# Entry of a sampled attention: positions in quarters on two queues, and the branch ahead of turning, distances and hats

### What is the reference?

```python
off = einsum('bqd,ed->bqe', Qp, Woff) + boff            # 16 heads x 5 positions
loc_x = mod(ref + off + loc, sign_lens)
ix = ((loc_x / (key_len - 1) * 2 - 1 + 1) * key_len - 1) / 2
x0 = floor(ix); dx = ix - x0; i0 = x0; i1 = x0 + 1
sk = 0.5 * ((1 - dx) * gather_pad0(Kh, i0) + dx * gather_pad0(Kh, i1))
sv = 0.5 * ((1 - dx) * gather_pad0(Vh, i0) + dx * gather_pad0(Vh, i1))
attn = softmax(einsum('bhqd,bhqkd->bhqk', Qh / sqrt(HD), sk))
ctx = einsum('bhqk,bhqkd->bhqd', attn, sv)
x = x + ctx @ Wo.T + bo
```

### What does the change do?

The positions are worked out and stored in four quarters of two tiles instead of two halves of four; every quarter has a semaphore of its own for its stores. The first quarter's four stores and four loads are shared between SyncE's queue and ScalarE's; SyncE then issues stores one quarter ahead of the loads. Splitting, turning, distances and hats of the first batches move from ahead of the branch into its near side, on GpSimd, TensorE and ScalarE. TensorE's order ahead of the branch becomes scores of batch 0, then the count over four quarters. The waits of the general side are adapted.

```diff
@@ -40,6 +40,8 @@
 CG = H // HG
+NQ = 4
+QT = TT // NQ
 WIN = 48
@@ -178,7 +180,7 @@
         ctxoT = sb("ctxoT", [P, T])
-        okc = sb("okc", [P, NH])
+        okc = sb("okc", [P, NQ])
@@ -268,7 +270,7 @@
-        s_ok, s_okn, s_flag, s_xst, s_xb = sem("ok"), sem("okn"), sem("flag"), sem("xst"), [sem(f"xb{k}") for k in range(4)]
+        s_ok, s_okn, s_flag, s_xst, s_xb = sem("ok"), sem("okn"), sem("flag"), [sem(f"xst{k}") for k in range(NQ)], [sem(f"xb{k}") for k in range(NQ)]
@@ -353,6 +355,23 @@
             return (len(MATS[0]) * E if layer else 0) + n * e + (n if part == DOWN else n - 1)
+
+        def store_positions(eng, k, groups):
+
+            ts = slice(QT * k, QT * (k + 1))
+            eng.wait_ge(s_pos, k + 1)
+            for c in groups:
+                eng.dma_start(xpos[c].rearrange("(i p) r -> p i r", p=P)[:, ts, :],
+                              xq[:, ts, c * HG * NK:(c + 1) * HG * NK]).then_inc(s_xst[k], 16)
+
+        def load_positions(eng, k, groups):
+
+            n = NBLK // NQ
+            eng.wait_ge(s_xst[k], 16 * CG)
+            for c in groups:
+                eng.dma_start(xb[c * P // CG:(c + 1) * P // CG, k * n:(k + 1) * n, :],
+                              bass.AP(xpos.tensor, c * T * HG * NK + k * n * QB * HG * NK,
+                                      [[NK, P // CG], [QB * HG * NK, n], [1, NK]])).then_inc(s_xb[k], 16)
@@ -392,19 +411,14 @@
-            n = NBLK // 4
-            for h in range(NH):
-                sp.wait_ge(s_pos, h + 1)
-                ts = slice(NTH * h, NTH * (h + 1))
-                for c in range(CG):
-                    sp.dma_start(xpos[c].rearrange("(i p) r -> p i r", p=P)[:, ts, :],
-                                 xq[:, ts, c * HG * NK:(c + 1) * HG * NK]).then_inc(s_xst, 16)
-                sp.wait_ge(s_xst, 16 * CG * (h + 1))
-                for k in range(2 * h, 2 * h + 2):
-                    for c in range(CG):
-                        sp.dma_start(xb[c * P // CG:(c + 1) * P // CG, k * n:(k + 1) * n, :],
-                                     bass.AP(xpos.tensor, c * T * HG * NK + k * n * QB * HG * NK,
-                                             [[NK, P // CG], [QB * HG * NK, n], [1, NK]])).then_inc(s_xb[k], 16)
+            store_positions(sp, 0, range(CG // 2))
+            store_positions(sp, 1, range(CG))
+            load_positions(sp, 0, range(CG // 2))
+            store_positions(sp, 2, range(CG))
+            load_positions(sp, 1, range(CG))
+            store_positions(sp, 3, range(CG))
+            load_positions(sp, 2, range(CG))
+            load_positions(sp, 3, range(CG))
             sp.wait_ge(s_flag, 1)
...
@@ -545,14 +559,15 @@
-            split_positions(0)
-            split_positions(1)
             pool.wait_ge(s_flag, 1)
             with pool.If(near == 1):
+                split_positions(0)
+                split_positions(1)
                 for g in range(NBATCH):
                     if g == 0:
-                        pool.wait_ge(s_xst, 16 * NH * CG)
+                        for k in range(NQ):
+                            pool.wait_ge(s_xst[k], 16 * CG)
                     if g in (1, 2):
@@ -774,15 +789,17 @@
             queries(0, range(HG))
-            turned_positions(0)
-            distances(0)
-            hats(0)
-            distances(1)
-            turned_positions(1)
-            hats(1)
+            store_positions(act, 0, range(CG // 2, CG))
+            load_positions(act, 0, range(CG // 2, CG))
             act.wait_ge(s_flag, 1)
             with act.If(near == 1):
+                turned_positions(0)
+                distances(0)
+                hats(0)
+                distances(1)
+                turned_positions(1)
+                hats(1)
                 for g in range(NBATCH + 2):
@@ -1116,23 +1133,24 @@
-            def positions(h):
-
-                ts = slice(NTH * h, NTH * (h + 1))
-                ht, ha, hy, hc, hr, hv = (half_tiles(ap, h) for ap in pos)
+            def positions(k):
+
+                ts = slice(QT * k, QT * (k + 1))
+                ht, ha, hy, hc, hr, hv = (ap[:, k * QT * HK:(k + 1) * QT * HK] for ap in pos)
                 def tiles(ap):
-                    return ap.rearrange("p (i j) -> p i j", i=NTH)
+                    return ap.rearrange("p (i j) -> p i j", i=QT)
                 def all_tiles(ap):
-                    return ap.unsqueeze(1).to_broadcast([P, NTH, HK])
-
-
+                    return ap.unsqueeze(1).to_broadcast([P, QT, HK])
+
+
+                h, at = k // 2, k % 2 * QT * HK
                 dve.wait_ge(s_off, h + 1)
-                link(dve.tensor_tensor(tiles(ht), ps[:, h, 0:NTH * HK].rearrange("p (i j) -> p i j", i=NTH),
+                link(dve.tensor_tensor(tiles(ht), ps[:, h, at:at + QT * HK].rearrange("p (i j) -> p i j", i=QT),
                                        all_tiles(la("boff")), ALU.add))
                 link(dve.tensor_tensor(tiles(ht), tiles(ht), all_tiles(la("point")), ALU.add))
-                link(dve.tensor_tensor(tiles(ht), tiles(ht), la("token")[:, ts].unsqueeze(2).to_broadcast([P, NTH, HK]), ALU.add))
+                link(dve.tensor_tensor(tiles(ht), tiles(ht), la("token")[:, ts].unsqueeze(2).to_broadcast([P, QT, HK]), ALU.add))
@@ -1142,14 +1160,14 @@
                 link(dve.scalar_tensor_tensor(out=hv, in0=hy, scalar=-0.5, in1=hc, op0=ALU.add, op1=ALU.add))
-                dve.tensor_tensor(tiles(hv), tiles(hv), la("base")[:, ts].unsqueeze(2).to_broadcast([P, NTH, HK]),
+                dve.tensor_tensor(tiles(hv), tiles(hv), la("base")[:, ts].unsqueeze(2).to_broadcast([P, QT, HK]),
                                   ALU.subtract).then_inc(s_pos, 1)
                 link(dve.tensor_scalar(ha, hr, 0.0, None, ALU.is_ge))
-                dve.wait_ge(s_pos, h + 1)
+                dve.wait_ge(s_pos, k + 1)
                 link(dve.scalar_tensor_tensor(out=hc, in0=hv, scalar=float(WIN - 1), in1=hc, op0=ALU.is_le, op1=ALU.mult))
-                dve.tensor_reduce(okc[:, h:h + 1], hc, X, ALU.add).then_inc(s_ok, 1)
+                dve.tensor_reduce(okc[:, k:k + 1], hc, X, ALU.add).then_inc(s_ok, 1)
...
@@ -1343,8 +1362,8 @@
-            for h in range(NH):
-                positions(h)
+            for k in range(NQ):
+                positions(k)
             link(dve.tensor_tensor(xres[:], xres[:], la("bo").unsqueeze(1).to_broadcast([P, TT, D]), ALU.add))
@@ -1672,7 +1691,7 @@
-                    pe.wait_ge(s_pos, g + 1)
+                    pe.wait_ge(s_pos, 2 * (g + 1))
                 if g >= 2:
@@ -1714,14 +1733,10 @@
-            turn_positions(0)
             scores(0)
-            distances(0)
-            distances(1)
-            turn_positions(1)
-            for h in range(NH):
-                pe.wait_ge(s_ok, h + 1)
-                last = pe.matmul(ps[0:1, 7, 0:1], okc[:, h:h + 1], ea("one"), start=(h == 0), stop=(h == NH - 1))
+            for k in range(NQ):
+                pe.wait_ge(s_ok, k + 1)
+                last = pe.matmul(ps[0:1, 7, 0:1], okc[:, k:k + 1], ea("one"), start=(k == 0), stop=(k == NQ - 1))
             last.then_inc(s_okn, 1)
@@ -1747,6 +1762,10 @@
+                turn_positions(0)
+                distances(0)
+                distances(1)
+                turn_positions(1)
                 scores(1)
@@ -1764,8 +1783,6 @@
             with pe.Else():
-                pe.wait_ge(s_xts, 2)
-                pe.wait_ge(s_abs, 2 * PIECES)
                 for i in range(TT):
```

More of the change, by code:

```diff
@@ L420, in _ @@
                 sp.wait_ge(s_qb, HG)
-                sp.wait_ge(s_hat, 2)
+                sp.wait_ge(s_picks, 1)
                 for k in range(4):
@@ L1249, in general_path @@
                 dve.wait_ge(s_qb, HG)
-                dve.wait_ge(s_hat, 2)
+                dve.wait_ge(s_picks, 1)
                 dve.wait_ge(s_qn, 1)
@@ L1256, in general_path @@
                 glink(last)
-                dve.wait_ge(s_xst, 16 * NH * CG)
+                for k in range(NQ):
+                    dve.wait_ge(s_xst[k], 16 * CG)
                 for k in range(4):
```

### What does the profiler show before the change?

The page is one execution under the profiler, slowest core; times in us unless marked ns, Lnnn a source line. Parts: engine busy times, 40 slices in busy tenths (PEclk is TensorE's granted clock), DMA queues, the critical chain, the costliest instruction groups (busy, mean ns, idle before and its releaser), DMA issues.

```text
span 690.6 us, 11931 instructions
## 1 busy us (share of the span) xinstructions
PE 587.3 (85%) x4295; PEld 446.1 (65%) x4295; DVE 520.3 (75%) x883; ACT 402.1 (58%) x662; POOL 348.4 (50%) x274
## 2 busy tenths in 40 slices
PE   5679999999999779999962676878855799999997
PEld 3447777778887557777741444555544688888885
DVE  5986999777877665777787296997975877777776
ACT  2606555665777466777733586766722566666663
POOL 0758667777888332233102087898890623333300
PEclk9958999999999679999996556665655799999999
DMA  9901000000000600000612600001000000000001
GB/s 327 305 6 32 1 0 1 1 0 1 0 1 1 244 1 0 1 1 0 198 46 14 55 18 24 27 26 33 29 14 4 0 1 0 1 1 0 1 1 30
DMA packets 37346, 25.07 MB, mean 36 GB/s; under 512 B 21428, under 2 KB 29792, under 8 KB 36772
## 3 DMA queue, kind: packets, MB, share of 16 engines
q1 hardware_dynamic: 37140, 23.54, 12.3%
q10 hardware_dynamic: 144, 0.72, 0.3%
HBM read 22.86 MB, written 1.40 MB: 35 GB/s over the span
## 4 chain that ended last, share of the span: by engine, by line
PE 73%; DVE 13%; ACT 7%; issue 4%; DMA 2%; POOL 1%; SPq 0%; DVEq 0%; ACTq 0%; POOLq 0%
PE ps L1407 18%; PE ps L1408 17%; PE ps L1409 17%; DVE mx L896 4%; PE ps L1705 3%; PE ps L1735 2%; PE ps L1435 2%; PE ps L1682 2%; ACT hat L760 2%; ACT attT L791 2%; PE ps L1746 2%; PE ps L1499 1%; PE ps L1390 1%; PE ps L1581 1%; PE ps L1582 1%
## 5 line engine op out<-in xcount | busy, mean ns | idle before, releaser
L524 POOL TENSOR_TENSOR pTl<-pT,pTh 128x512 fp32r<-128x512 f32 (+1 forms) x102 | 130.2, 1293 | 38.0 <-ACT pTh L668 35.4
L1078 DVE TENSOR_TENSOR hl<-ps,hh 128x512 fp32r<-128x512 f32 x128 | 86.2, 684 | 32.4 <-ACT hh L709 31.8
L667 ACT ACTIVATE pT<-ps 128x512 f32<-128x512 f32 (+1 forms) x102 | 61.2, 600 | 60.3 <-DVE ps L961 54.7
L464 POOL CAST wh<-w 128x512 fp32r<-128x512 f32 x32 | 19.2, 612 | 139.8 <-PE ps L1409 139.8
L1407 PE MATMUL ps<-lnTl,wh 128*128 128x512 f32 x192 | 78.2, 408 | 3.8 <-ACT sg L825 2.7
L1408 PE MATMUL ps<-lnTh,wl 128*128 128x512 f32 x192 | 77.2, 402 | 0.0
L1409 PE MATMUL ps<-lnTh,wh 128*128 128x512 f32 x192 | 77.0, 401 | 0.0
L825 ACT ACTIVATE sg<-ps,late 128x512 f32<-128x512 f32 x64 | 44.1, 690 | 47.2 <-PE ps L1409 47.1
L935 DVE TENSOR_TENSOR ps<-ps,pT 128x512 f32<-128x512 f32 x100 | 69.1, 691 | 2.7 <-ACT pT L667 0.7
L1374 DVE SCALAR_TENSOR_TENSOR ps<-ps,late,sg 128x512 f32<-128x512 f32 x64 | 48.3, 756 | 29.4 <-ACT sg L825 29.4
L562 POOL TENSOR_TENSOR steps<-hat,sc 128x1920 f32<-128x1920 f32 x16 | 54.6, 3412 | 26.2 <-DVE sc L1225 26.0
(11 more groups left out here) (215 smaller groups left out, 1364.1 us busy)
## 6 DMA issues: line engine op xcount, KB each, us to landing
w<-in_w SPq DMA_DIRECT2D x3, 2048.0 KB, 8.6
ctxT<-in_ctxT SPq DMA_DIRECT2D x3, 1024.0 KB, 10.3
vwin<-window_values SPq DMA_DIRECT2D x16, 192.0 KB, 2.8
late<-in_late SPq DMA_DIRECT2D x1, 1048.5 KB, 12.6
early<-in_early ACTq DMA_DIRECT2D x1, 705.5 KB, 6.6
xres<-in_x SPq DMA_DIRECT2D x1, 512.0 KB, 6.0
window_values<-vst SPq DMA_DIRECT2D x1, 512.0 KB
out_x<-xres SPq DMA_DIRECT2D x2, 256.0 KB, 2.4
```

What stands on the lines that cost most here:

```text
L524: pool.tensor_tensor(pTl[0:n, j % NPB, :], pT[0:n, j % NPB, :], pTh[0:n, j % NPB, :].bitcast(F32), ALU.subtract).then_inc(s_pl, 1)
L667: act.activation(pT[0:n, j % NPB, :], ps[0:n, score_bank(j), :], ACT.Exp).then_inc(s_p, 1)
L1078: dve.tensor_tensor(hl[:, n % 2, c, :], raw, hh[:, n % 2, c, :].bitcast(F32), ALU.subtract).then_inc(s_hl, 1)
```

### How fast was the old version?

| | |
|---|---|
| median of 3 runs | 693.34 us (690.55 to 693.9) |
| the profiled execution, its own time | 692.48 us |
| its span in the profile | 690.6 us |
| mean granted TensorE clock | 0.865 of full speed |
| busy: PE / DVE / ACT / POOL | 587.3 / 520.3 / 402.1 / 348.4 us |

### What was predicted before the run?

The prediction took a serial entry into the sampled attention, not an engine at its peak, as the bound. 693.3 + 3.0 us at the first exponential gave 696.3, less a little for ScalarE's slack: 696.0 us, range 691.8 to 699.5.

### Faster or slower?

The kernel needs nearly the same time, 0.41% more.

The changed kernel takes 695.14 us (median, 693.39 to 697.82) beside 692.49 us (690.55 to 696.11) for the kernel before, measured together: a ratio of 1.0041, 95% interval 1.003 to 1.0053. That is 0.41% or about 2.7 us more. The profiled execution has a span of 694.3 us.

What follows compares the result with a forecast made beforehand.

Steps and rivals of the forecast that it cites:

- Main cause: Entry to sampled attention: splitting, turning, distances and hats wait for the branch; first split +5.3 us, first exponential +3.0 us.
- The positions: VectorE position arithmetic: a quarter takes about 4.4 us (an estimate) instead of 3.2; four quarters end near 383.6.
- The branch: After the bias sum: flag starts near 385.0, branch open near 386.3, 7.5 us earlier than before.
- From the split to the exponential: First batches: split +5.3 us, hats of batch 1 at 397.3 (about +4.5), first exponential about 401.7 (+3.0).
- The two credits in that sum: TensorE's scores no longer between turning and distances, returning some 0.8 us; ScalarE's 1.48 us wait for TensorE vanishes.
- The two queues: First quarter's transfers: they land before the branch opens, so their second queue buys nothing.
- What stays to the end: Sixteen batches: everything later hangs on the first exponential, so nearly all of the 3 us stays, less a little ScalarE slack.
- The strongest way to be no slower: Batch loop: ScalarE runs ahead, VectorE's idle time takes up the late exponential; with the earlier branch about 692 us.

### Why was the prediction right, and where one step was too simple?

Forecast were 696.0 us, 2.7 us above the 693.34 measured by then, because the splitting, turning, distances and hats would have to wait for the branch. The range was 691.8 to 699.5, with a chance of 0.50 for a change within 0.5%. Measured were 695.14 us against 692.49, a ratio of 1.0041 (1.003 to 1.0053).

**Main cause.** The change makes the first batches' splitting, turning, distances and hats wait for the branch. The flag that opens it is written 7.6 us earlier than before, but the quarters, which make the positions 5.0 us longer, keep it from coming when the data lands, and the first split starts 5.1 us later. The first exponential comes 2.7 us later than before (35.45 against 32.75 us after the first position operation), and the kernel became 2.65 us slower. Both halves of the change are needed for it. With the quarters and the two queues alone the exponential came 0.2 us later and the kernel took 691.74 us beside 692.41 (ratio 0.9996, 0.9979 to 1.0013). With the move alone it came 2.3 us earlier and the kernel took 690.19 us (ratio 0.9978, 0.9955 to 1.0). If the two effects simply added up, the exponential would come 2.1 us earlier; it comes 2.7 us later, so their interaction is 4.8 us, close to the 5.0 us by which the quarters lengthen the positions. Beside the move alone, the change delays flag, first split and exponential by 5.0 us each, and the median from 690.19 to 695.14 us.

**The positions.** It was said that a quarter takes about 4.4 us instead of 3.2, from the slope between a 1024-element and a 320-element sum. That held: four quarters took 17.73 us, 4.43 each, since a 160-element sum takes 0.33 us where a 320-element one takes 0.49. The Trainium skill, "VectorE: DVE Perf Modes", section on the TRN2 errata, gives an fp32 tensor_tensor of N elements (N + 151) / 0.96 ns; estimates from it are 324 and 491 ns, and the traces agree with 0.33 and 0.49 us.

**The branch.** The flag was expected near 385.0 and the branch open near 386.3; they came at 384.88 and, by GpSimd's first split, at 386.10. Moving the flag ahead of the 1.22 us bias sum drew flag, split and exponential all forward by 0.9 us, which shows that the branch sets the entry of the changed kernel.

**From the split to the exponential.** Expected were a second batch's hats at 397.3 and the exponential at about 401.7. They were 397.22 and 401.35. The two credits in that sum were real: TensorE no longer does 1.5 us of scores between turning and distances (0.6 us came back of the 0.8 expected, while the split was 5.1 us later and not 5.3), and ScalarE no longer waits 1.48 us for TensorE ahead of the distance pieces. One small term was left out: before the change ScalarE stood idle for 0.22 us ahead of the exponential, waiting for VectorE, and that is gone too. So the exponential came 2.7 us later, where 3.0 were expected.

**The two queues.** It was said that they buy nothing because the data lies there before the branch opens. That is so, and they buy nothing even where the data is waited for: with the work put back ahead of the branch, the first split started 15.17 us after the first position operation, against 15.08 before. SyncE issued its two loads 2.27 us after ScalarE's, behind the second quarter's stores. Quarters and queues were not tried apart from each other.

**What stays to the end.** This step was too simple. It was said that everything later hangs on the first exponential, so that nearly all of the shift stays. For the change itself the sum came out (2.65 us of time for 2.7 us at the exponential), in part by luck. With the exponential put ahead of two distance pieces on ScalarE, it came 0.9 us earlier and the kernel was no shorter (696.15 us, ratio 1.0063, 1.0039 to 1.0086), and the 0.9 us of the earlier flag did not shorten it either (695.35 us, ratio 1.0059, 1.0042 to 1.0077); 0.9 us less would have been a ratio of 1.0026 in both. In the traced executions the sixteen batches took 111.91 us before, 112.73 us after the change and between 112.06 and 114.77 us in the four experiments, with equal work on VectorE and GpSimd. Their length goes with TensorE's granted clock (0.65 in the short loops, 0.61 to 0.62 in the long ones). One batch shows the path, through the steps in which it waits for TensorE: with a batch's clock at 0.68 its values and turning took 0.76 and 0.66 us, with it at 0.50 they took 1.08 and 1.11 us, which is 0.77 of the 0.78 us by which the batch is longer. That a shift of the entry causes another clock pattern is not shown, since each kernel has one trace, and a single trace need not be typical: with the move alone the traced loop was 2.9 us longer than before, though the timed median was 2.2 us lower. So why the two gains of 0.9 us did not reach the end stays open; the longer loops of their traces are where they were lost.

**The other side.** The strongest way to be no slower was that idle time in the loop takes the late exponential up. It didn't in the traced execution: there the last weighting comes 3.5 us later than before, 0.8 us more than the exponential.

### What carries over to other kernels?

Before work is put behind a run-time branch, compare when its data arrives with when the branch can open: here data after 15.1 us met a flag after 14 us with halves (nothing lost) and after 19 us with quarters (the first split 5 us later). Splitting a chain of fourteen short VectorE operations cost 2.5 us for every additional part, while the transfer behind it gained nothing, so look first at what the queue issues between the store and its load. And a microsecond gained at the entry of a pipelined loop is worth only what the loop's last batch keeps of it: read that batch too, and judge by timed runs, since one trace need not be typical.

### What did the runs show of the hardware?

In the six traced executions the same sixteen batches, with the same busy time on VectorE (97.7 to 98.0 us) and GpSimd (97.5 to 97.7 us), took 111.91 to 114.77 us. What differed was TensorE's granted clock, 0.65 against 0.61 to 0.62, though TensorE is no bottleneck by its busy share there; it sits in the chain with short steps. A first exponential 2.3 us earlier than before came with a loop 2.9 us longer, and one 0.9 us earlier than in the changed kernel with loops 1.4 and 1.5 us longer, each at the lower mean clock; that the shift is the reason is not shown. The switch to the exponential's table cost 1.28 us, and the exponential began directly behind it (load at 396.39, exponential at 397.68, with the exponential ahead of the distance pieces). From the write of the flag to the first split on GpSimd it took 1.22 us (384.88 to 386.10 in the changed kernel), and to the first product on VectorE 1.31 us (392.52 to 393.83 in the kernel before).
